# Cross-attention on one core: key tiles' f32 products batched by eight, and the six score and maximum banks regrouped three and three

## The edit

The maxima get three single banks in place of two pairs, with one reduction of 512 columns for every tile in place of one of 1024 for every two (2048 reductions for 1024). The scores get a third bank. The f32 products are called in another place: after the third tile of every eight, two `values` calls (the eight tiles before) and one `denominators` call (one set of eight further back) follow each other. The fold of four finished heads, once in four heads, uses two maxima banks one after the other, and ScalarE copies the denominator out at tile 11 of the next head in place of tile 8.

```diff
@@ -328,8 +328,8 @@
 
     HEADS = B * H
     TILES = KEYS // P
-    PAIRS = TILES // 2
-    WIDE = KEYS // (2 * KC)
+    CHUNKS = KEYS // KC
+    SETS = TILES // 8
     LEAD = 10
     TURN = 57
     RING = 16
...
@@ -337,7 +337,7 @@
         sb = lambda name, shape, dt=F32: ctx.enter_context(nc.sbuf_tensor(name, shape, dt))
         sem = lambda name: ctx.enter_context(nc.semaphore(name))
         bank = lambda name, n: ctx.enter_context(nc.psum_tensor(name, [P, n, 512], F32))
-        ps_m, ps_s, ps_o, ps_d = bank("ps_max", 4), bank("ps_score", 2), bank("ps_out", 1), bank("ps_den", 1)
+        ps_m, ps_s, ps_o, ps_d = bank("ps_max", 3), bank("ps_score", 3), bank("ps_out", 1), bank("ps_den", 1)
         idn, idr, ones, fold = sb("idn", [P, P]), sb("idr", [P, P], F32R), sb("ones", [P, HD]), sb("fold", [P, HD])
         bv_s = sb("bv_s", [P, G])
         kst, qst = sb("kst", [P, 3, KEYS], F32R), sb("qst", [P, 3, T], F32R)
...
@@ -364,9 +363,9 @@
         use_of_shift = lambda n: 0 if n == 0 else 1 + (TILES + 1) * (n - 1) + TURN
 
 
-        first_after = lambda m: min(PAIRS * (HG * m + HG + 1) + (22 + LEAD) // 2, PAIRS * HEADS)
-        use_of_max = lambda y: y + sum(first_after(m) <= y for m in range(B * G))
-        use_of_fold = lambda m: first_after(m) + m
+        first_after = lambda m: min(TILES * (HG * m + HG + 1) + 22 + LEAD, TILES * HEADS)
+        use_of_max = lambda x: x + 2 * sum(first_after(m) <= x for m in range(B * G))
+        use_of_fold = lambda m: first_after(m) + 2 * m
 
         @block.sync
         def _(sp):
...
@@ -414,7 +413,7 @@
             def shift(n):
                 S = use_of_shift(n)
                 act.wait_ge(score_mm, S + 1)
-                act.activation(qst[STACK:STACK + 1, n % 3, :], ps_s[STACK:STACK + 1, S % 2, :], ACT.Copy).then_inc(score_used, 1)
+                act.activation(qst[STACK:STACK + 1, n % 3, :], ps_s[STACK:STACK + 1, S % 3, :], ACT.Copy).then_inc(score_used, 1)
 
             def exp(n, i):
                 S, tile = use_of_score(n, i), TILES * n + i
@@ -448,7 +447,7 @@
                     exp(n, i)
                     if n and i == 2:
                         keep_out(n - 1)
-                    if n and i == 8:
+                    if n and i == 11:
                         keep_den(n - 1)
                     if n and n % HG == 0 and i == 32:
                         bias(n // HG - 1)
@@ -461,15 +460,14 @@
             dve.memset(ones[:], 1.0).then_inc(ready, 1)
             dve.memset(fp(nmax_w[:]), 0.0).then_inc(ready, 1)
 
-            def maxima(y):
-                U, n, k = use_of_max(y), y // PAIRS, y % PAIRS
+            def maxima(x):
+                U, n, i = use_of_max(x), x // TILES, x % TILES
                 dve.wait_ge(max_mm, U + 1)
-                dve.tensor_reduce(tile_max[:, n % 2, k // WIDE, k % WIDE:k % WIDE + 1],
-                                  ps_m[:, 2 * (U % 2):2 * (U % 2) + 2, :].rearrange("p a k -> p (a k)"), AX_X, ALU.max,
+                dve.tensor_reduce(tile_max[:, n % 2, i // CHUNKS, i % CHUNKS:i % CHUNKS + 1], ps_m[:, U % 3, :], AX_X, ALU.max,
                                   negate=True).then_inc(max_used, 1)
 
             def shift(n):
-                dve.wait_ge(max_used, use_of_max(PAIRS * (n + 1) - 1) + 1)
+                dve.wait_ge(max_used, use_of_max(TILES * (n + 1) - 1) + 1)
                 if n:
                     dve.wait_ge(score_mm, use_of_shift(n - 1) + 1)
                 else:
@@ -479,18 +477,19 @@
             def divide(m):
                 U = use_of_fold(m)
                 dve.wait_ge(max_mm, U + 1)
-                dve.reciprocal(inv[:], ps_m[:, 2 * (U % 2) + 1, :]).then_inc(inv_made, 1)
-                dve.wait_ge(inv_made, m + 1)
+                dve.reciprocal(inv[:], ps_m[:, U % 3, :]).then_inc(max_used, 1)
+                dve.wait_ge(max_used, U + 1)
+                dve.wait_ge(max_mm, U + 2)
                 if m >= 2:
                     dve.wait_ge(stored, 16 * (m - 1))
-                dve.tensor_tensor(att[:, m % 2, :], ps_m[:, 2 * (U % 2), :], inv[:], ALU.mult).then_inc(max_used, 1)
+                dve.tensor_tensor(att[:, m % 2, :], ps_m[:, (U + 1) % 3, :], inv[:], ALU.mult).then_inc(max_used, 1)
 
             for n in range(HEADS):
-                for k in range(PAIRS):
-                    y = PAIRS * n + k
-                    if n > HG and n % HG == 1 and y == first_after(n // HG - 1):
+                for i in range(TILES):
+                    x = TILES * n + i
+                    if n > HG and n % HG == 1 and x == first_after(n // HG - 1):
                         divide(n // HG - 1)
-                    maxima(y)
+                    maxima(x)
                 shift(n)
             divide(B * G - 1)
 
@@ -507,31 +506,28 @@
         @block.tensor
         def _(pe):
             def max_scores(x):
-
-                n, i, y = x // TILES, x % TILES, x // 2
-                t, c, U = i // (2 * WIDE), i % (2 * WIDE), use_of_max(y)
-                if x % 2 == 0 and U >= 2:
-                    pe.wait_ge(max_used, U - 1)
+                n, i, U = x // TILES, x % TILES, use_of_max(x)
+                t, c = i // CHUNKS, i % CHUNKS
+                if U >= 3:
+                    pe.wait_ge(max_used, U - 2)
                 if i == 0:
                     pe.wait_ge(stack_in[n % 3], 96 * (n // 3 + 1))
-                mm = pe.matmul(ps_m[:, 2 * (U % 2) + x % 2, :], qst[0:STACK, n % 3, t * P:(t + 1) * P],
-                               kst[0:STACK, n % 3, c * KC:(c + 1) * KC], start=True, stop=True)
-                if x % 2 == 1:
-                    mm.then_inc(max_mm, 1)
+                pe.matmul(ps_m[:, U % 3, :], qst[0:STACK, n % 3, t * P:(t + 1) * P],
+                          kst[0:STACK, n % 3, c * KC:(c + 1) * KC], start=True, stop=True).then_inc(max_mm, 1)
 
             def shift(n):
                 S = use_of_shift(n)
                 pe.wait_ge(nmax_made, n + 1)
-                if S >= 2:
-                    pe.wait_ge(score_used, S - 1)
+                if S >= 3:
+                    pe.wait_ge(score_used, S - 2)
                 for t in range(TT):
-                    mm = pe.matmul(ps_s[:, S % 2, t * P:(t + 1) * P], nmax_w[:, t, :], idr[:], start=True, stop=True)
+                    mm = pe.matmul(ps_s[:, S % 3, t * P:(t + 1) * P], nmax_w[:, t, :], idr[:], start=True, stop=True)
                 mm.then_inc(score_mm, 1)
 
             def scores(n, i):
                 S = use_of_score(n, i)
-                pe.wait_ge(score_used, max(S - 1, use_of_shift(n) + 1))
-                pe.matmul(ps_s[:, S % 2, :], kst[0:STACK + 1, n % 3, i * P:(i + 1) * P], qst[0:STACK + 1, n % 3, :],
+                pe.wait_ge(score_used, max(S - 2, use_of_shift(n) + 1))
+                pe.matmul(ps_s[:, S % 3, :], kst[0:STACK + 1, n % 3, i * P:(i + 1) * P], qst[0:STACK + 1, n % 3, :],
                           start=True, stop=True).then_inc(score_mm, 1)
 
             def values(q):
@@ -547,13 +543,13 @@
                 mm.then_inc(pv_mm, 1)
 
             def denominators(d):
-                n, k = 8 * d // TILES, d % (TILES // 8)
+                n, k = 8 * d // TILES, d % SETS
                 if k == 0 and n:
                     pe.wait_ge(den_kept, n)
                 pe.wait_ge(summed, 2 * d + 2)
                 for j in range(HG):
                     mm = pe.matmul(ps_d[j * HD:(j + 1) * HD, 0, :], ones[:], pair[:, (2 * d + j // 2) % 4, j % 2, :],
-                                   start=(k == 0), stop=(k == TILES // 8 - 1))
+                                   start=(k == 0), stop=(k == SETS - 1))
                 mm.then_inc(den_mm, 1)
 
             def fold_group(m):
@@ -561,11 +557,11 @@
                 pe.wait_ge(max_used, U - 1)
                 pe.wait_ge(out_kept, HG * (m + 1))
                 pe.wait_ge(den_kept, HG * (m + 1))
-                for src, half in ((out_s, 0), (den_s, 1)):
+                for src, half in ((den_s, 0), (out_s, 1)):
                     for j in range(HG):
-                        mm = pe.matmul(ps_m[j * HD:(j + 1) * HD, 2 * (U % 2) + half, :], fold[:], src[:, j, :],
+                        mm = pe.matmul(ps_m[j * HD:(j + 1) * HD, (U + half) % 3, :], fold[:], src[:, j, :],
                                        start=True, stop=True)
-                mm.then_inc(max_mm, 1)
+                    mm.then_inc(max_mm, 1)
 
             pe.wait_ge(idr_made, 1)
             pe.wait_ge(ready, 3)
@@ -581,14 +577,20 @@
                     if x % TILES == 3 and n + 1 < HEADS:
                         shift(n + 1)
                     scores(n, i)
-                    if i % HG == 2 and TILES * n + i >= 6:
-                        values((TILES * n + i - 6) // HG)
-                    if i % 8 == 7 and TILES * n + i >= 15:
-                        denominators((TILES * n + i - 15) // 8)
+
+                    k = (TILES * n + i) // 8
+                    if i % 8 == 2 and k:
+                        values(2 * k - 2)
```

(23 more changed lines are left out.)

## The program it belongs to

```python
x = x + xattn(layernorm(x), ctx_1024, ctx_1024, Wq, bq, Wk, bk, Wv, bv, Wo, bo)

# inside xattn: B = 2, 16 heads of 32, 512 queries, 8192 keys, all float32
scores = einsum('bqhd,bkhd->bhqk', q, k) / sqrt(HEAD_DIM)
probs = softmax(scores, axis=-1)
out = einsum('bhqk,bkhd->bqhd', probs, v)
```

## The kernel as it stood

| what | before |
|---|---|
| median of 3 runs | 3506.5 us (3504.2 to 3507.73) |
| the profiled execution's own time, and its span | 3503.2 us, 3501.4 us |
| mean granted TensorE clock | 0.973 of full speed |
| maxima (L467 on VectorE), first and last start | 784.0 to 2855.5 us |
| busy in 1500 to 1900 us: PE, DVE, ACT, POOL | 395.23, 239.14, 235.71, 231.44 us of 400 |
| L425, ScalarE's Exp of one score bank | 598 ns each, 2048 of them |
| L505, GpSimd's sum over four tiles | 2378 ns each, 512 of them |

### One profiled run, no edit

The page is one execution under the profiler, slowest core; times in us unless marked ns, Lnnn a source line. Parts: engine busy times, 40 slices in busy tenths (PEclk is TensorE's granted clock), DMA queues, the critical chain, the costliest instruction groups (busy, mean ns, idle before and its releaser), DMA issues. The chain is left out here.

```text
span 3501.4 us, 39504 instructions
## 1 busy us (share of the span) xinstructions
PE 3326.5 (95%) x15864; PEld 1793.9 (51%) x15864; DVE 1724.3 (49%) x1693; ACT 1652.6 (47%) x2727; POOL 1365.3 (39%) x573
## 2 busy tenths in 40 slices
PE   7999999969999999999999999999999996879899
PEld 5888888854443443443433443443443432734677
DVE  4222222217556556556556556556556532555343
ACT  3333333313555555555565565565565563257100
POOL 0000000022555555555555555555555564226100
PEclk9999999987999999999999999999999998979899
DMA  5555555563232232242242242242242202452011
GB/s 186 194 194 194 194 193 194 195 166 76 63 89 51 66 89 51 62 93 51 60 95 51 59 96 51 58 97 51 54 101 51 54 13 91 162 164 54 26 49 48
DMA packets 148067, 340.34 MB, mean 97 GB/s; under 512 B 12040, under 2 KB 78216, under 8 KB 134032
## 3 DMA queue, kind: packets, MB, share of 16 engines
q1 hardware_dynamic: 147888, 337.87, 34.5%
HBM read 216.19 MB, written 121.63 MB: 96 GB/s over the span
## 5 line engine op out<-in xcount | busy, mean ns | idle before, releaser
L467 DVE TENSOR_REDUCE tile_max<-ps_max 128x1 f32<-128x1024 f32 x1024 | 1228.6, 1222 | 824.4 <-PE ps_max L517 824.4
L425 ACT ACTIVATE prob<-ps_score 128x512 f32<-128x512 f32 x2048 | 1187.1, 598 | 843.4 <-PE ps_score L534 808.2
L505 POOL TENSOR_TENSOR pair<-prob 128x1024 f32<-128x1024 f32 x512 | 1217.7, 2378 | 926.8 <-ACT prob L425 926.8
L517 PE MATMUL ps_max<-kst,qst 96*128 96x512 f32 x2048 | 929.4, 458 | 37.4 <-ACT idr L412 27.4
L534 PE MATMUL ps_score<-qst,kst 97*128 97x512 f32 x2048 | 870.4, 426 | 27.3 <-ACT prob L425 9.5
L517 PEld LDWEIGHTS ps_max<-kst,qst 96*128 96x128 f32 x2048 | 391.3, 193 | 779.5 <-issue 612.1
L545 PE MATMUL ps_out<-prob,val 128*32 128x512 f32 x4096 | 545.5, 605 | 0.0
L534 PEld LDWEIGHTS ps_score<-qst,kst 97*128 97x128 f32 x2048 | 384.7, 188 | 293.4 <-ACT prob L425 260.1
L499 POOL MEMSET kst<- 1x24576 f32 x1 | 20.6, 20572 | 761.0 <-POOLq L236 761.0
L555 PE MATMUL ps_den<-pair,ones 128*32 128x512 f32 x2048 | 272.7, 605 | 1.3 <-POOL pair L505 1.3
L301 DVE TENSOR_TENSOR clo<-raw,chi 128x2048 fp32r<-128x2048 f32 x31 | 71.1, 2292 | 365.0 <-ACT chi L283 365.0
(11 more groups left out here) (205 smaller groups left out, 2371.1 us busy)
## 6 DMA issues: line engine op xcount, KB each, us to landing
kst<-k_split SPq DMA_DIRECT2D x96, 1024.0 KB, 11.8
raw<-in_ctx_t SPq DMA_DIRECT2D x32, 1024.0 KB, 6.0
k_split<-p_kh SPq DMA_DIRECT2D x128, 256.0 KB, 3.1
k_split<-p_kl SPq DMA_DIRECT2D x128, 256.0 KB, 3.4
v_cross<-p_val SPq DMA_DIRECT2D x32, 1024.0 KB, 5.1
val<-v_cross SPq DMA_DIRECT2D x32, 1024.0 KB, 17.7
e_raw<-in_expert_w SPq DMA_DIRECT2D x8, 1024.0 KB, 4.9
qst<-q_split SPq DMA_DIRECT2D x96, 64.0 KB, 12.2
```

What stands on the lines that cost most here:

```text
L425: act.activation(prob[:, tile % RING, :], ps_s[:, S % 2, :], ACT.Exp, scale=SCALE).then_inc(score_used, 1)
L467: dve.tensor_reduce(tile_max[:, n % 2, k // WIDE, k % WIDE:k % WIDE + 1], ps_m[:, 2 * (U % 2):2 * (U % 2) + 2, :].rearrange("p a k -> p (a ...
L505: pool.tensor_tensor(pair[:, k % 4], prob[:, s:s + 2, :], prob[:, s + 2:s + 4, :], ALU.add).then_inc(summed, 1)
L517: mm = pe.matmul(ps_m[:, 2 * (U % 2) + x % 2, :], qst[0:STACK, n % 3, t * P:(t + 1) * P], kst[0:STACK, n % 3, c * KC:(c + 1) * KC], start= ...
```

## On the chip

The kernel now needs 6.5% less time.

The median fell from 3507.11 us to 3278.53 us (3276.09 to 3286.21, 4 runs), a ratio of 0.9351 with a 95% interval of 0.9340 to 0.9362. The profiled execution took 3276.09 us with a span of 3274.3 us, 227 us less than before.

The account below looks back on a forecast made before the run. VectorE's reductions were to bound each eight-tile period outside the f32 calls: 4.7 us plus 2.85 gives 7.55 against 8.06, some 130 us over 256 periods, less about 5 us for the first 74 tiles; forecast 3370 us, range 3300 to 3440.

Parts of the forecast that it names:

- the period of 7.55 us: Cross-attention, eight tiles: 4.7 us up to the f32 calls plus 2.85 us for them, against 8.06 us before; some 130 us saved.
- reductions 0.67 us apart: VectorE's 512-column maxima reductions, back to back, counted at 0.67 us each; the eighth product waits for the fifth, 3.98 us.
- f32 calls of 2.85 us: The three joined f32 calls on TensorE: at most 3.0 us, estimated at 2.85 us with two seams saved.
- 0.4 us from the last score to the f32 calls: On TensorE, the f32 calls were to start about 0.4 us after the eighth tile's score product, at 4.7 us.
- VectorE sets the period after: Outside the f32 calls, VectorE's reductions set the rest of the period, 4.7 us; ScalarE and GpSimd stay below it.
- The 74 tiles ahead of the first score: Tiles before the first score: about 5 us more, at 0.67 us each against 1.222 us a pair.
- The strongest way to the other side: Long f32 stretch starves VectorE, reductions 0.8 us apiece, f32 at 3.0 us: period 8.33 us, about 3575 us; chance of slower 0.10.

## Looking back

### Why the prediction had the direction right and the size too small

**Main cause of the result.** The kernel went from 3507 to 3279 us above all because the scores got a third bank. All eight PSUM banks were in use, so it came from the maxima, which went from two pairs to three single banks. With the banks alone, the f32 products left in their old places, the kernel took 3311.2 us, 197.5 us less than before; with only the maxima on single banks and still two score banks it took 3488.6 us, 22 us less. So the third score bank is worth 5.0% there, some 175 us. Taken out of the whole change it costs 151 us (3430.0 us). Batching the f32 products alone gave 57 us (3451.7 us), and on top of the banks 33 us; in both cases nearly 30 us of what it saved went back at the folds, as told below.

**Why a bank weighs so much.** A score bank is away for about 1.1 us: 0.43 us from the start of the product to the start of Exp (1500.47 to 1500.90), 0.6 us of Exp, and some 0.1 us until TensorE's next product runs. Two banks then give one score every 0.55 to 0.6 us; with two of them the changed kernel shows starts at 1614.01, 1614.58 and 1615.20. TensorE needs only 0.47 us for a tile's two products. Three banks would give one in 0.37 us by the same sum, so the ring of banks no longer binds. ScalarE itself still takes 0.53 us a tile, but three banks let TensorE run ahead of it, and Exp catches up during the next f32 call. In the old order of the f32 products the third bank takes 0.35 us off every four tiles between f32 calls (2.41 to 2.06 us) and 0.33 us off every three (1.93 to 1.60 us), 0.7 us a period of eight tiles, or 0.7 x 256 = some 175 us. Before, TensorE's weight loads waited on Exp for 43.5 of 400 us; after, for 3.7.

**The step that failed: the period of 7.55 us.** The prediction built the new period of eight tiles from VectorE's chain of reductions and came to 7.55 us, half a microsecond less than 8.06, and so to some 130 us. It is 7.05 us, 1.01 us less. Its form was right: 0.54 us to the first reduction, five reductions, 0.1 us of restart, 0.33 us to the score, and the f32 calls. The sizes were off, all to one side, and 0.50 us in 256 periods is 128 us:

- reductions 0.67 us apart, in place of 0.60: the eighth product starts 3.68 us after the first (1500.13 to 1503.81), not 3.98. This is 0.30 of the 0.50 us. The 687 ns of another reduction of that size was right as a duration (680 ns here), but the next one starts 0.08 us before the recorded end of the one ahead. The two reductions of the kernel before, 2.35 us together and 1.222 us each, showed an overlap of 0.09 us.
- f32 calls of 2.85 us, in place of 2.72: 0.13 us.
- 0.4 us from the last score to the f32 calls, in place of 0.33: 0.07 us.

With the right period the forecast gain would have been 259 us; the folds (once in four heads), which it left out, took 32 us of that back, and 229 us were measured.

**Right: VectorE sets the period after.** With reductions of half the width the kernel took 3173.2 us, and the period fell from 7.05 to 6.67 us. But this is also why the batch brought so little: with the banks alone TensorE never waits inside a period of 7.3 us. Joining the calls takes about 0.27 us of f32 out of it, and 0.36 us of changes into and out of an f32 call (the eight tiles take 3.96 us in one piece, 4.32 in three), which leaves the 6.67 us that the kernel with half-width reductions shows. Eight tiles in one piece then make TensorE wait 0.38 us for reductions, and only 0.3 us is left.

**Left out: the score banks.** The prediction counted three banks for the maxima alone, and didn't ask what two score banks would do in the same period. It had no price for the part that carries two thirds of the gain or more; the period came out near only because it took for granted that Exp stays behind VectorE. That holds with three banks; with two the changed kernel's period was 7.6 us, close to the forecast's 7.55 us by luck and from another cause.

**Left out: the fold.** Once in four heads VectorE divides for 3.4 us, and the maxima products find no bank. Before, a head with a fold took 2.8 us more than another, after 7.4 us: 32 us in seven heads. TensorE stood 1.97 us, and then showed a granted clock of 0.50, its 1.2 GHz level, for about 6 us, in which the joined `values` calls took 3.42 us for 1.74. With the fold moved next to the f32 calls the kernel took 3241.9 us, 37 us less, a fold 2.4 us, and the clock stayed at 1.00. With the f32 products in their old places the fold cost 3.3 us, TensorE stood 1.0 us at each, and the mean clock of that 400 us stretch was 1.00: it's the batch that left TensorE nothing to do beside the reciprocal. On top of the banks it saved 2.2 us a head (59.2 to 57.0) and gave back 7 x (7.4 - 3.3) = 29 us here. The Trainium skill ("TensorE: Matmul & The Clock Gate", Part 1: The HAM clock gate) says that a gate sets TensorE's clock by how busy the engine has been; the trace agrees, 1.00 before the stand and 0.50 after it.

**Wrong but small.** The 74 tiles ahead of the first score were to cost 5 us more; the first shift products start at 823.61 us and not at 825.48, 1.9 us earlier. The forecast of 3370 us also lies some 10 us below its own sum (3506.5 - 130 + 5).

**The strongest way to the other side** was a starved VectorE, 0.8 us per reduction, 3575 us (its terms add up to a period of 8.36 us, not the 8.33 given). Once begun, reductions ran without a gap at 0.60 us; nothing of it was seen.

### What to carry to other kernels

For every ring of banks compute the round trip (product start to consumer start, consumer, restart) over the number of banks, and compare it with the producer's own time per bank: 1.1 us over two against 0.47 us was the limit here, over three it wasn't, and that bank was worth more than any order of the work that was tried. More banks don't make the consumer itself faster (0.53 us an Exp, 0.60 us a reduction): they let the producer run ahead for as many tiles as there are banks, so compare the consumer's own pace too, over the stretch in which it can catch up. Joining small calls into a long one pays only as far as the engines beside it can work from their buffers in the meantime. Put an engine's rare long operation, here a reciprocal of 3.4 us, beside work of TensorE that doesn't need the same banks: a stand of 2 us cost 5 us more a time, and 1.7 us of that were the two `values` calls at half clock.

### What the runs showed of the hardware that was not expected

- Operations of one engine overlap in the records. Eight reductions of 680 ns took 4.87 us, 0.60 us apart, and eight Exp of 605 ns 4.28 us, (4.28 - 0.605) / 7 = 0.53 us apart. A chain is summed from distances of starts, not from mean durations. The Trainium skill ("VectorE: DVE Perf Modes", The DRAIN you can't avoid) says that the next VectorE operation doesn't start until the pipe has emptied, and adds that one that isn't held back starts earlier. The trace shows the earlier start, 0.60 us apart for records of 0.68.
- An f32 call of four strips took 1.0 us alone, and three in a row 2.72 us, of which the first two took 0.87 us each (1.74 us).
- A stand of TensorE of 1.97 us at full clock was followed by about 6 us at half clock. Two stands of 1.0 us, in the kernel with the f32 products in their old places, left the mean clock of the 400 us around them at 1.00.
